# A decoder block on eight cores: one order of stages for all engines, or an order for each

### What does this kernel compute?

```python
# layer 1: gated delta rule, 8 key and 16 value heads of 128, 256 tokens
mixed = silu(causal_conv4(x @ W_qkv)); q, k, v = split(mixed)
beta, g = sigmoid(x @ W_b), -exp(A_log) * softplus(x @ W_a + dt_bias)
S = S * exp(g); S = S + k * ((v - k @ S) * beta); o = q @ S      # for each token
x = layernorm(x + (rmsnorm(o) * norm_weight * silu(x @ W_z)) @ W_out)
# layer 2: cross attention over 256 context rows, 16 heads, q_big of 384, scores over 64
q_big = rope(einsum((x @ Wq.T), w_kc_q)); q_r = q_big @ W_qr; k_r = rope(ctx) @ W_kr
x = layernorm(x + (softmax(q_r @ k_r.T) @ rope(ctx) @ w_kc_kv.T) @ Wo.T)
# layer 3: ternary feed forward, 512 -> 2048 -> 512
xq = quantize(norm(x)); p = silu(xq @ sign(W_g).T) * (xq @ sign(W_u).T)
x = layernorm(x + p @ sign(W_d).T)
```

### Which lines change?

Each of the four compute engines has an order of stages of its own, in both layers. The order of the loads in layer 2 is another as well. The order of the projected tiles comes from TensorE's list. TensorE's wait for the second pack of constants (l_16) and for ScalarE's gate step (a_pre), which stood in one gate stage, stand now at the first stages that use them. The stages themselves are the same, as many as before.

```diff
-LAYER_1 = """
-gate.0.0 pj.0.0.0 pj.0.0.1 pj.0.1.0 gate.0.1 tap.0.0 gate.0.2 conv.0.0.1 gate.0.3 gate.0.4 conv.0.0.2 split.2
-conv.0.0.3 pj.0.1.1 conv.0.1.1 conv.0.1.2 tap.0.1 pj.0.2.0 split.3 split.4 split.5 tap.0.2 conv.0.1.3 busy.0.0
-conv.0.2.1 conv.0.2.2 conv.0.2.3 split.6 conv.0.3.1 tap.0.3 silu.0.0 conv.0.3.2 tap.0.4 pj.0.2.1 conv.0.3.3 split.7
-split.8 pj.0.3.0 tap.0.5 pj.0.3.1 conv.0.4.1 split.9 pj.0.4.0 busy.0.1 conv.0.4.2 tap.0.6 silu.0.1 pj.0.4.1
...
-proj_out.2.0.2 lev_t.3.0 proj_out.2.1.1 lev_y.3.1 lev_t.3.1 z.3.0 onorm.2.1 lev_y.3.2 mask.3.2 proj_out.2.0.3
-split.46 lev_t.3.2 acc.2.0 proj_out.2.1.2 solve0.3.0 proj_out.2.1.3 acc.2.1 solve1.3.0 z.3.1 solve2.3.0 split.47
-context_keys.0.0 state.3.0 state.3.1 ksqs.3 z.3.2 solve0.3.1 z.3.3 solve1.3.1 onorm.3.0 context_keys.0.1 solve2.3.1
-first_queries.0.0 onorm.3.1 osum.3 ot.3.0 ot_gate.3.0 outs.3 context_keys.0.2 proj_out.3.0.0 first_queries.0.1
-context_keys.0.3 proj_out.3.0.1 proj_out.3.0.2 ot_gate.3.1 warm.0.0 ot.3.1 acc.3.0 apply.0.0 proj_out.3.0.3
-proj_out.3.1.0 proj_out.3.1.1 proj_out.3.1.2 proj_out.3.1.3 acc.3.1 xturn.0.0 seed.0.0 warm.0.1 warm.0.2 warm.0.3
-warm.0.4 warm.0.5 apply.0.1 warm.0.6 xturn.0.1 warm.0.7 warm.0.8
-"""
...
-LAYER_2 = """
-A.0 rope.0.0 sign.0.0 rope.0.1 sign.0.1 rope.0.2 B.0.0 B.0.1 split_q.2 A.1 B.0.2 sign.0.2 C.0 B.1.0 split_k.2
-rope.1.0 D.0 sign.1.0 busy.0.0 rope.1.1 rope.1.2 scale.0 B.1.1 busy.0.1 B.1.2 A.2 busy.0.2 busy.0.3 split_o.0
-sign.1.1 busy.0.4 busy.0.5 busy.0.6 busy.0.7 busy.0.8 busy.0.9 busy.0.10 split_q.3 busy.0.11 rope.2.0 E.0 C.1 B.2.0
-B.2.1 F.0 rope.2.1 sign.1.2 D.1 B.2.2 rope.2.2 split_q.4 A.3 split_k.4 G.0 scale.1 rope.3.0 sign.2.0 C.2 E.1
...
+LAYER_1 = {
+    "tensor": """
+gate.0.0 pj.0.0.0 pj.0.0.1 pj.0.1.0 gate.0.3 pj.0.1.1 pj.0.2.0 pj.0.2.1 busy.0.0 pj.0.3.0 pj.0.3.1 pj.0.4.0 busy.0.1
+pj.0.4.1 busy.0.2 pj.0.5.0 pj.0.5.1 pj.0.6.0 pj.0.6.1 busy.0.3 pj.0.7.0 pj.0.7.1 kv.0 pj.1.0.0 decay.0.0 decay.0.1
+pj.1.0.1 pj.1.1.0 ssq.0 kht.0 pj.1.1.1 kk.0 pj.1.2.0 pj.1.2.1 jac.0.0 busy.0.4 jac.0.1 jac.0.2 pj.1.3.0 jac.0.3
+pj.1.3.1 jac.0.4 busy.0.5 jac.0.5 pj.1.4.0 jac.0.6 pj.1.4.1 jac.0.7 busy.0.6 busy.0.7 busy.0.8 busy.0.9 jac.0.8
+pj.1.5.0 jac.0.9 busy.0.10 busy.0.11 pj.1.5.1 jac.0.10 pj.1.6.0 busy.0.12 jac.0.11 busy.0.13 pj.1.6.1 jac.0.12
...
+proj_out.2.1.2 lev_y.3.2 proj_out.2.1.3 lev_t.3.2 solve0.3.0 z.3.0 solve1.3.0 z.3.1 solve2.3.0 context_keys.0.0
+state.3.0 state.3.1 ksqs.3 solve0.3.1 z.3.2 solve1.3.1 z.3.3 solve2.3.1 ot.3.0 outs.3 context_keys.0.1
+context_keys.0.2 proj_out.3.0.0 warm.0.0 proj_out.3.0.1 warm.0.1 proj_out.3.0.2 ot.3.1 proj_out.3.0.3 proj_out.3.1.0
+proj_out.3.1.1 proj_out.3.1.2 proj_out.3.1.3 warm.0.2 xturn.0.0 seed.0.0 warm.0.3 context_keys.0.3 warm.0.4 warm.0.5
+warm.0.6 warm.0.7 xturn.0.1 warm.0.8
+""",
+    "scalar": """
+gate.0.0 gate.0.1 tap.0.0 split.2 gate.0.4 tap.0.1 split.3 tap.0.2 split.4 silu.0.0 tap.0.3 split.5 split.6 tap.0.4
+split.7 split.8 tap.0.5 silu.0.1 split.9 tap.0.6 silu.0.2 tap.0.7 kv.0 silu_q.0 squares.0 decay.0.0 decay.0.1 tap.1.0
...
+    "vector": """
+gate.0.0 gate.0.1 gate.0.2 conv.0.0.1 conv.0.0.2 conv.0.0.3 gate.0.4 conv.0.1.1 conv.0.1.2 conv.0.1.3 conv.0.2.1
+conv.0.2.2 conv.0.2.3 conv.0.3.1 conv.0.3.2 conv.0.3.3 conv.0.4.1 conv.0.4.2 conv.0.4.3 conv.0.5.1 conv.0.5.2
...
+    "gpsimd": """
+split.2 split.3 split.4 split.5 split.6 split.7 split.8 split.9 pre.0 squares.0 krs.0 decay.0.0 decay.0.1 split.10
+split.11 plus_one.0 split.12 mask.0.1 split.13 kdec.0 split.14 split.15 split.16 split.17 split.18 split.19 mask.0.2
...
+LAYER_2 = {
+    "tensor": """
+A.0 B.0.0 B.0.1 A.1 B.0.2 C.0 B.1.0 D.0 busy.0.0 busy.0.1 busy.0.2 busy.0.3 busy.0.4 busy.0.5 B.1.1 busy.0.6 B.1.2 A.2
+busy.0.7 busy.0.8 busy.0.9 busy.0.10 E.0 busy.0.11 C.1 F.0 B.2.0 B.2.1 D.1 B.2.2 A.3 G.0 E.1 B.3.0 F.1 C.2 B.3.1 D.2
+G.1 B.3.2 A.4 E.2 C.3 B.4.0 B.4.1 F.2 D.3 B.4.2 A.5 E.3 G.2 B.5.0 F.3 C.4 B.5.1 D.4 A.6 B.5.2 G.3 C.5 E.4 B.6.0 B.6.1
...
+    "scalar": """
+sign.0.0 A.0 sign.0.1 A.1 sign.0.2 split_q.2 C.0 sign.1.0 sign.1.1 D.0 split_k.2 A.2 sign.1.2 E.0 split_q.3 C.1
+split_o.0 F.0 split_q.4 sign.2.0 sign.2.1 split_o.1 D.1 A.3 sign.2.2 E.1 F.1 C.2 split_k.4 sign.3.0 D.2 split_o.2
+split_q.5 A.4 E.2 sign.3.1 C.3 sign.3.2 sign.4.0 split_o.3 F.2 D.3 sign.4.1 split_k.6 A.5 E.3 split_q.6 sign.4.2 F.3
...
+    "vector": """
+A.0 rope.0.0 rope.0.1 rope.0.2 A.1 rope.1.0 D.0 rope.1.1 rope.1.2 scale.0 A.2 rope.2.0 F.0 rope.2.1 D.1 scale.1 A.3
+rope.2.2 F.1 rope.3.0 rope.3.1 D.2 scale.2 rope.3.2 A.4 rope.4.0 rope.4.1 F.2 D.3 scale.3 rope.4.2 A.5 F.3 rope.5.0
+D.4 rope.5.1 rope.5.2 A.6 scale.4 rope.6.0 rope.6.1 F.4 D.5 rope.6.2 scale.5 A.7 rope.7.0 rope.7.1 D.6 rope.7.2 F.5
...
+    "gpsimd": """
+rope.0.1 rope.0.2 split_q.2 rope.1.1 rope.1.2 split_k.2 split_q.3 split_o.0 split_q.4 rope.2.1 split_o.1 rope.2.2
+rope.3.1 split_k.4 rope.3.2 split_o.2 split_q.5 rope.4.1 split_o.3 split_k.6 rope.4.2 split_q.6 split_q.7 rope.5.1
+rope.5.2 split_o.4 split_o.5 rope.6.1 rope.6.2 rope.7.1 rope.7.2 split_o.6 split_o.7
...
 LOADS_2 = """
-rope_table.0 rope_table.1 wr.0 wq.2 wk.1 wo.0 sign.3 wq.3 sign.4 wr.1 sign.5 wq.4 sign.6 wk.2 wo.2 wq.5 sign.7
-sign.8 wq.6 sign.9 wo.3 sign.10 sign.11 wk.3 sign.12 wr.2 wo.4 sign.13 sign.14 wr.3 sign.15 wq.7 sign.17 sign.16
-wo.5 wo.6 sign.18 sign.19 wo.7 sign.22 sign.20 sign.21 sign.23
+wr.1 rope_table.0 rope_table.1 wq.3 sign.4 wr.0 wq.2 sign.3 wk.1 sign.5 sign.7 wq.4 wo.0 sign.6 sign.8 sign.10 wq.5
+wo.2 wk.2 sign.9 wq.6 sign.11 wo.3 sign.12 wk.3 wr.2 sign.13 wr.3 sign.15 sign.14 wq.7 wo.4 sign.16 wo.5 sign.19
+sign.18 sign.17 sign.20 sign.22 wo.6 wo.7 sign.23 sign.21
 """
 
...
-        program = list(stages(LAYER_1))
+        programs = {engine: list(stages(table)) for engine, table in LAYER_1.items()}
...
-        for name, g, *args in program:
+        for name, g, *args in programs["tensor"]:
...
-        def run(eng, fns):
-            for name, g, *args in program:
+        def run(engine, fns):
+            for name, g, *args in programs[engine]:
                 if name in fns:
                     fns[name](*((g, g % 2) if name not in ONCE else (g,) if name == "split" else ()), *args)
...
                         pe.wait_ge(l_32, 16)
                         pe.matmul(B[1][:, 0:NT * HV], upto, gate, start=True, stop=True).then_inc(p_G, 1)
                         pe.matmul(B[2][:, 0:NT * HV], after, gate, start=True, stop=True).then_inc(p_G, 1)
-                    if n == 4:
-                        pe.wait_ge(l_16, 16)
-                        pe.wait_ge(a_pre, 6)
...
                 def kv(f, q):
+                    if f == 0:
+                        pe.wait_ge(a_pre, 6)
                     pe.wait_ge(a_silu, f * 4 + 1)
...
                 def decay(f, q, c):
+                    if f == c == 0:
+                        pe.wait_ge(l_16, 16)
                     pe.wait_ge(g_bg, f * 2 + c + 1)
...
                 def busy(n):
 
+                    if n == 0:
+                        pe.wait_ge(l_16, 16)
                     pe.matmul(X[:, 0:2 * P], e.ident16, e.warm[:, 0:2 * P], start=True, stop=True)
...
 
-        def run(eng, fns):
-            for name, u, *args in stages(LAYER_2):
+        def run(engine, fns):
+            for name, u, *args in stages(LAYER_2[engine]):
                 if name in fns:
```

More of the change, by code:

```diff
@@ L280 @@
[L280 to L284, removed]
@@ L285 @@
-scale.6 G.5 split_o.7 C.7 E.6 F.6 sign.6.2 D.7 G.6 E.7 sign.7.0 scale.7 F.7 sign.7.1 G.7 sign.7.2
-"""
+LAYER_1 = {
[4 more added lines that the diff above has]
+pj.1.3.1 jac.0.4 busy.0.5 jac.0.5 pj.1.4.0 jac.0.6 pj.1.4.1 jac.0.7 busy.0.6 busy.0.7 busy.0.8 busy.0.9 jac.0.8
@@ new lines @@
+pj.1.5.0 jac.0.9 busy.0.10 busy.0.11 pj.1.5.1 jac.0.10 pj.1.6.0 busy.0.12 jac.0.11 busy.0.13 pj.1.6.1 jac.0.12
+pj.1.7.0 jac.0.13 busy.0.14 pj.1.7.1 busy.0.15 jac.0.14 busy.0.16 busy.0.17 z.0.0 turn.0 lev_y.0.0 lev_t.0.0 busy.0.18
+lev_y.0.1 busy.0.19 z.0.1 lev_t.0.1 z.0.2 lev_y.0.2 lev_t.0.2 solve0.0.0 kv.1 solve1.0.0 z.0.3 solve2.0.0 ssq.1
+decay.1.0 state.0.0 decay.1.1 state.0.1 ksqs.0 kht.1 pj.2.0.0 solve0.0.1 kk.1 pj.2.0.1 solve1.0.1 pj.2.1.0 jac.1.0
+pj.2.1.1 jac.1.1 jac.1.2 solve2.0.1 jac.1.3 pj.2.2.0 jac.1.4 pj.2.2.1 jac.1.5 outs.0 ot.0.0 jac.1.6 pj.2.3.0 jac.1.7
@@ new lines @@
+pj.2.3.1 jac.1.8 pj.2.4.0 proj_out.0.0.0 jac.1.9 proj_out.0.0.1 jac.1.10 pj.2.4.1 jac.1.11 proj_out.0.0.2 jac.1.12
+pj.2.5.0 jac.1.13 ot.0.1 pj.2.5.1 jac.1.14 pj.2.6.0 proj_out.0.1.0 turn.1 pj.2.6.1 proj_out.0.1.1 lev_y.1.0
+proj_out.0.1.2 lev_t.1.0 proj_out.0.0.3 lev_y.1.1 pj.2.7.0 lev_t.1.1 pj.2.7.1 lev_y.1.2 z.1.0 lev_t.1.2 proj_out.0.1.3
+solve0.1.0 kv.2 z.1.1 solve1.1.0 z.1.2 solve2.1.0 ssq.2 decay.2.0 state.1.0 kht.2 decay.2.1 state.1.1 kk.2 ksqs.1
+z.1.3 jac.2.0 pj.3.0.0 pj.3.0.1 jac.2.1 pj.3.1.0 jac.2.2 solve0.1.1 pj.3.1.1 jac.2.3 solve1.1.1 pj.3.2.0 jac.2.4
@@ new lines @@
+solve2.1.1 pj.3.2.1 jac.2.5 outs.1 jac.2.6 ot.1.0 pj.3.3.0 jac.2.7 pj.3.3.1 proj_out.1.0.0 jac.2.8 proj_out.1.0.1
```

(37 more changed lines are left out.)

41 lines of the change are left out of this document (33 added, 8 removed).

### What did one profiled run look like?

How to read it: one execution, slowest core, us unless ns; L and a number is a source line. 1 busy time by engine, 2 the same in 40 slices (tenths; PEclk the granted TensorE clock), 3 DMA queues, 4 the chain that set the end, 5 groups by cost and what they waited for, 6 DMA issues and landing times. The chain is left out here.

```text
span 397.3 us, 7805 instructions; the slowest of 8 cores (393.7 to 397.3 us)
## 1 busy us (share of the span) xinstructions
PE 369.1 (93%) x3017; PEld 294.5 (74%) x3017; DVE 239.3 (60%) x477; ACT 233.6 (59%) x496; POOL 249.1 (63%) x215
## 2 busy tenths in 40 slices
...
GB/s 156 323 302 277 25 158 2 200 107 2 0 102 114 2 2 2 0 135 81 0 2 270 233 4 217 332 241 162 148 267 268 86 250 138 157 13 1 2 0 53
DMA packets 11701, 48.04 MB, mean 121 GB/s; under 512 B 1296, under 2 KB 1808, under 8 KB 9872
## 3 DMA queue, kind: packets, MB, share of 16 engines
q1 hardware_dynamic: 11664, 47.54, 42.7%
...
HBM read 47.01 MB, written 0.52 MB: 120 GB/s over the span
## 5 line engine op out<-in xcount | busy, mean ns | idle before, releaser
L1221 POOL TENSOR_TENSOR w_low<-wp,w_high 128x512 fp32r<-128x512 f32 x31 | 40.1, 1309 | 23.8 <-ACT w_high L892 23.6
L574 PE MATMUL bank<-xh,w_high 128*128 128x256 f32 x192 | 43.5, 323 | 4.3 <-ACT w_high L892 3.4
L1721 POOL TENSOR_TENSOR rot<-rot 128x1024 f32<-128x1024 f32 (+1 forms) x16 | 29.3, 1840 | 28.5 <-DVE rot L1636 28.5
L574 PE MATMUL bank<-xl,w_high 128*128 128x256 f32 x192 | 37.1, 289 | 0.0
L574 PE MATMUL bank<-xh,w_low 128*128 128x256 f32 x192 | 37.0, 289 | 0.0
L574 PEld LDWEIGHTS bank<-xh,w_high 128*128 128x128 f32 x192 | 29.9, 200 | 5.8 <-issue 3.9
L817 PE MATMUL bank<-wo,at 128*128 128x512 f32 x64 | 33.9, 622 | 0.0
L1221 POOL TENSOR_TENSOR w_low<-wz,w_high 128x512 fp32r<-128x512 f32 x16 | 20.4, 1279 | 18.7 <-ACT w_high L892 18.7
L574 PEld LDWEIGHTS bank<-xl,w_high 128*128 128x128 f32 x192 | 29.9, 198 | 0.0
L574 PEld LDWEIGHTS bank<-xh,w_low 128*128 128x128 f32 x192 | 29.8, 198 | 0.0
L1634 DVE TENSOR_TENSOR rot<-bank,cosq 128x512 f32<-128x512 f32 x24 | 16.5, 686 | 17.3 <-PE bank L1459 15.7
...
## 6 DMA issues: line engine op xcount, KB each, us to landing
...
```

Of the source, the lines that this page charges most:

```text
L574: ins = pe.matmul(bank, w[:, k, :], x[:, k, :], start=(k == 0 and part == 0), stop=(k == DC - 1 and part == 2))
L1221: pool.tensor_tensor(wl[n % RING], raw_tile(n), wh[n % RING].bitcast(F32), ALU.subtract).then_inc(g_wl, 1)
L1721: pool.tensor_tensor(rot[:, tiles], rot[:, tiles], rot2[:, tiles], ALU.add).then_inc(g_rope, 1)
```

### What were the times without the change?

| what | before |
|---|---|
| median of 3 runs | 399.75 us (399.48 to 400.39) |
| span of the profiled execution, slowest core | 397.3 us |
| fastest core of the same execution | 393.7 us |
| TensorE matmul busy | 369.1 us (93%) |
| VectorE busy | 239.3 us (60%) |
| ScalarE busy | 233.6 us (59%) |
| GpSimd busy | 249.1 us (63%) |
| hardware DMA queue | 47.54 MB, 42.7% of 16 engines' span |

### What was predicted before the run?

TensorE was taken to set the time through most of the span, leaving only its idle time to win. 399.75 - 3 (layer 1) + 2 (head of layer 2) gave about 398.8 us, between 394.5 and 402.8.

### What happened to the run time?

Slower: a run takes 8.1% more time than it did.

The changed kernel is slower by 8 per cent: the ratio to the kernel before is 1.081, with a 95% interval of 1.079 to 1.083. The profiled execution spans 429.8 us on the slowest core and 418.2 us on the fastest; before, the two stood 3.6 us apart.

The account below looks back on a forecast made before the run.

Parts of the forecast that it names:

- 3 us won in layer 1: Layer 1: 2 us from TensorE's idle stretches and 1 us from the moved context_keys stage, 3 us in all.
- 2 us lost at the head of layer 2: Start of layer 2: later wqr and wq.2 loads delay C.0 and its copy, about 2 us lost.
- TensorE's idle time where the change acts: Block solve in layer 1: 2.40 us idle from 40 us and 1.35 from 60 us; 2 us to be won.
- its rival: The strongest way to the other side: layer 1 wins only 2 us; ends at 402.7 us; slower given 0.32.
- The moved context_keys stage: End of layer 1: moved from before the last output projection into the layer norm, replacing warm-up matmuls; wins 1 us.
- The head of layer 2: C.0 ends about 1.6 us later, wq.2 comes some 4 us later, C.0's copy behind it; about 2 us lost.
- TensorE would be full afterwards: Layer 2 behind its head: TensorE is full, so it does not give back the about 2 us lost.
- The strongest way to the other side: Head of layer 2: late wq.2 holds up C.0's copy, D.0 and A.2 for 5 us; ends at 402.7 us.

### Why was the prediction wrong?

**What it said.** 398.8 us, between 394.5 and 402.8, with 3 us won in layer 1 and 2 us lost at the head of layer 2. It came to 431.6 and 432.6 us. The main cause is the new order of stages in layer 1: with the old lists of layer 1 put back and everything else left changed, the kernel took 411.0 us, so that order accounts for about 21 of the 32 us lost.

**Layer 1: the step that failed.** The prediction counted TensorE's idle time where the change acts, 3.75 us from 40 to 80 us, took 2 us of it as won, and had no term for a loss in layer 1, not even in its rival, in which the layer wins 2 us. It assumed that an order that moves no work can at worst leave the idle time as it was. But 14.6 us of idle time in 237 is what a good order had reached, and that number sets no limit to what another order costs. Layer 1 lost 19.9 us: TensorE's idle time rose by 13.0 us and its busy time by 6.9.

**How an order costs that much.** Each engine works strictly along its list, so a stage that waits holds up all stages behind it. With only GpSimd's new list in layer 1, and the kernel otherwise as before, the time was 422.0 us, 22.6 us more. There GpSimd waited 4.48 us in split.19, which makes the low part of a weight tile, for ScalarE while the mask stage mask.0.2 stood behind it, and TensorE waited 3.30 us for that mask. In the changed kernel, where the other lists moved along, TensorE's waits are other ones (3.9 us for mneg, a masked product that VectorE makes for the block inverse, 2.1 us for yl, 1.6 us for kraw), and none is longer than 1.7 us. With the new lists in group 0 alone the kernel took 407.3 us, and the changed kernel was 16.0 of its 19.9 us behind when TensorE began the third group's kv stage, so the loss has no single place but lies mostly in the first half of the layer. What share of layer 1's loss in the changed kernel comes through GpSimd's list, and what through the three others, is open: no run separates it.

**Contention: not foreseen, real, and not the main cause.** VectorE's operations with all operands in SBUF slow down beside GpSimd: mneg took 1598 ns instead of 682. With eight GpSimd operations moved beside mneg, the kernel before took 409.9 us, so an order that brings contention about cost 10 us there. But in the changed kernel, with GpSimd held until mneg was made and the stages pre.1 to pre.3 moved back, the kernel took 430.6 us: low parts came later and TensorE waited 3.3 us for them. And with GpSimd's new list alone, TensorE was idle in layer 1 for as long as in the changed kernel (27.4 and 27.6 us), while VectorE's busy time there had grown by 3.1 us and not by 12.9. The Trainium skill, page "SBUF — State Buffer", section "SBUF: two separate sides", says that VectorE and GpSimd share one pair of ports under an exclusive lock, which a VectorE operation with two SBUF inputs takes too, and that the loser waits for the whole instruction. The trace agrees in kind: two mneg operations and two of GpSimd's, 1.28 and 2.5 us for a pair alone, took from 44.25 to 47.76 us together, close to their sum of 3.8.

**The clock: the second term left out.** The prediction took a wait at its own length. The slowest core spent 47.8 us at 1.2 GHz, against 19.3, and TensorE's busy time grew by 12 us. Nine unread matmuls in one gap of 2.1 us ended layer 1 of the kernel with the eight moved GpSimd operations 2.4 us earlier on the middle one of its cores; unread matmuls in five gaps of the changed kernel brought it from 431.6 and 432.6 to 422.9 and 427.4 us. The falls differ from core to core, and so do the spans: the slowest core of the changed kernel is 6.3 us over the middle one, and 0.6 us before. The metric takes the slowest.

**The moved context_keys stage.** It was to win 1 us by moving into the layer norm; it stood among the first stages of the last output projection, not ahead of them. From the last group's turn to the first matmul of layer 2 it is 42.0 us after and 42.6 before, so 0.6 us at most.

**The head of layer 2: right in kind, too small.** C.0, the first head pair's product with wqr, was to end 1.6 us later because wqr is loaded later; it ended 2.2 us later in the layer. The load of wq.2, a weight tile that ScalarE copies ahead of C.0's result, was to come some 4 us later and to bring the loss to about 2 us; ScalarE took it up 7.0 us later. D.0, the stage that reads C.0's copy, began 3.8 us later, and A.2, the third pair's projection, 6.3 us later, with TensorE at 1.2 GHz from 272.8 to 283.1 us. On the middle one of the eight cores D.0 began 2.2 and A.2 3.2 us later, near the 2 us of the prediction. The assumption that TensorE would be full afterwards failed: behind A.2 its idle time in the layer rose from 1.5 to 5.7 us, and the layer lost another 6.4 us. The strongest way to the other side, as the prediction told it, had a stall of 5 us here and ended at 402.7; it had the head of layer 2 about right and layer 1 wrong.

**The load order cannot be judged by itself.** With the old load order put back and the new lists kept, TensorE no longer waited for wqr and D.0 began as early in the layer as before, but the kernel took 448.4 us, 16 us more. ScalarE waited 9.48 us for the load of a sign stage, which makes feed forward signs for later, with the softmax behind it. Lists and load order belong together.
